# A two-layer mixture kernel: phase B's result rows are added into the output by the store

## The diff under test

Phase A stores its rows (result and residual) to `out`, by token. Phase B's store adds its rows to those in `out` (`compute_op=ALU.add` of the indirect DMA) and goes straight from the tile that ScalarE evicted; the tensor `sums_b`, its filling, its loads and VectorE's addition are gone. Before the first store of phase B, GpSimd waits for all stores of phase A. The rows of the stores (`dest_now`) are made by VectorE for up to four steps at once, where GpSimd made them step by step. In ScalarE's iteration the high part of step i+2 comes ahead of the eviction of step i-2. The record's destination in `rows_a` is now the token, put by ScalarE, as that of `rows_b` was.

```diff
@@ -41,8 +41,7 @@
 PAIRS = 2 * PHASE
 
 XRING, RRING = 6, 8
-ARING, YRING, ORING = 14, 6, 10
-SUMS_BEHIND, FINISH_BEHIND, DEST_AHEAD = 8, 3, 2
+ARING, ORING = 14, 10
 BATCHES = [(0, 4), (4, 8), (8, 12), (12, 15), (15, 19)]
 LAST0 = BATCHES[-1][0]
 
@@ -58,7 +57,26 @@
 PARTS = [0] + [surely_full(BATCHES[b][1]) for b in EARLY_BATCH]
 EARLY = PARTS[-1]
 REST = PHASE - EARLY
-assert YRING * D + (ARING - EARLY) * ROW <= E1 * CTX and ORING * D <= E1 * CTX
+
+
+def dest_groups():
+
+    groups = []
+    for s in range(EARLY, PAIRS):
+        if s == EARLY or s == PHASE or len(groups[-1]) == 4 or s % ARING in (0, EARLY):
+            groups.append([])
+        groups[-1].append(s)
+    return groups
+
+
+GROUPS = dest_groups()
+
+
+def group_of(s):
+    return next(i for i, g in enumerate(GROUPS) if s in g)
+
+
+assert (ARING - EARLY) * ROW <= E1 * CTX and ORING * D <= E1 * CTX
 UP_PIECES = 2 * KB
 PIECES = UP_PIECES + E2
 PIECE0 = 3
@@ -290,25 +305,15 @@
                 rows = slice(row, row + P)
                 sp.dma_start(rows_a[rows, :], fill_a).then_inc(filled, 16)
                 sp.dma_start(rows_b[rows, :], fill_b).then_inc(filled, 16)
-                sp.dma_start(sums_b[rows, :], fill_b[:, 0:D]).then_inc(filled, 16)
-            row_of = {}
+
             def load_pair(s):
                 if s >= ARING:
                     sp.wait_ge(stored[(s - ARING) % ORING], 16 * ((s - ARING) // ORING + 1))
-                row_of[s] = sp.value_load(pair_row[0:1, s:s + 1], min_val=0, max_val=DUMMY)
+                row = sp.value_load(pair_row[0:1, s:s + 1], min_val=0, max_val=DUMMY)
                 rows = rows_a if s < PHASE else rows_b
-                sp.dma_start(pair_slot(s), rows[bass.ds(row_of[s], P), :]).then_inc(pair_landed[s % ARING], 16)
-                if s < PHASE:
-                    del row_of[s]
-
-            def load_sum(s):
-                n = s - PHASE
-                if n >= YRING:
-                    sp.wait_ge(pair_done, s - YRING + 1)
-                sp.dma_start(pair_sum[:, n % YRING, :],
-                             sums_b[bass.ds(row_of.pop(s), P), :]).then_inc(sum_landed[n % YRING], 16)
-
-            sp.wait_ge(filled, 3 * 16 * (NB + 1))
+                sp.dma_start(pair_slot(s), rows[bass.ds(row, P), :]).then_inc(pair_landed[s % ARING], 16)
+
+            sp.wait_ge(filled, 2 * 16 * (NB + 1))
             for part in range(len(EARLY_BATCH)):
                 sp.wait_ge(lists_ready, part + 1)
                 for i in range(RRING):
@@ -319,17 +324,11 @@
             sp.wait_ge(lists_ready, len(EARLY_BATCH) + 1)
             for i in range(RRING):
                 sp.wait_ge(scattered_a[i], 16 * rec_users(i, STEPS))
-            for s in range(EARLY, PAIRS + SUMS_BEHIND):
+            for s in range(EARLY, PAIRS):
                 if s == PHASE:
                     for i in range(RRING):
                         sp.wait_ge(scattered_b[i], 16 * rec_users(i, STEPS))
-                if s < PAIRS:
-                    load_pair(s)
-                if s - SUMS_BEHIND == PHASE:
-                    for i in range(ORING):
-                        sp.wait_ge(stored[i], 16 * ((PHASE - i + ORING - 1) // ORING))
-                if s - SUMS_BEHIND >= PHASE:
-                    load_sum(s - SUMS_BEHIND)
+                load_pair(s)
 
         @block.gpsimd
         def _(pool):
@@ -385,26 +384,22 @@
                 whole, hi, lo = piece(n)
                 nc.gpsimd.tensor_tensor(lo, whole, hi.bitcast(F32), ALU.subtract).then_inc(w2_lo_ready, 1)
 
-            def take_dest(s):
-                if s == EARLY:
-                    pool.wait_ge(surplus_ready, 1)
-                pool.wait_ge(pair_landed[s % ARING], 16 * (s // ARING + 1))
-                at = slice(s - EARLY, s - EARLY + 1)
-                nc.gpsimd.tensor_tensor(dest_now[:, at], pair_meta(s, DEST).bitcast(U32), off_limit[:, at],
-                                        ALU.add).then_inc(dest_taken, 1)
-
             def store(s):
-                if EARLY <= s + DEST_AHEAD < PAIRS:
-                    take_dest(s + DEST_AHEAD)
-                pool.wait_ge(pair_done, s + 1)
-                to, last = (sums_b, XROWS - 1) if s < PHASE else (out, TOKENS - 1)
+                if s < PHASE:
+                    pool.wait_ge(pair_done, s + 1)
+                else:
+                    pool.wait_ge(evicted, s - PHASE + 1)
+                if s == PHASE:
+                    for i in range(ORING):
+                        pool.wait_ge(stored[i], 16 * ((PHASE - i + ORING - 1) // ORING))
                 rows = pair_meta(s, DEST).bitcast(U32)
                 if s >= EARLY:
                     rows = dest_now[:, s - EARLY:s - EARLY + 1]
-                    pool.wait_ge(dest_taken, s - EARLY + 1)
+                    pool.wait_ge(dest_taken, group_of(s) + 1)
                 nc.gpsimd.indirect_dma_start(
-                    out=to, out_offset=bass.IndirectOffsetOnAxis(ap=rows, axis=0),
-                    in_=pair_out[:, s % ORING, :], in_offset=None, bounds_check=last, oob_is_err=False,
+                    out=out, out_offset=bass.IndirectOffsetOnAxis(ap=rows, axis=0),
+                    in_=pair_out[:, s % ORING, :], in_offset=None, bounds_check=TOKENS - 1, oob_is_err=False,
+                    compute_op=ALU.bypass if s < PHASE else ALU.add,
                 ).then_inc(stored[s % ORING], 16)
 
             pool.wait_ge(owners_ready, 1)
@@ -505,8 +500,8 @@
                 sc.wait_ge(rstd2_ready, t1)
                 for at in (0, META + D):
                     nc.scalar.activation(rec[:, s0:s1, at + RSTD], rstd2[:, t0:t1], ACT.Copy)
-                    last = nc.scalar.activation(rec[:, s0:s1, at + MEAN], mean_var2[:, t0:t1, 0], ACT.Copy)
-                last = nc.scalar.activation(rec[:, s0:s1, REC - 1].bitcast(I32), sorted_f[:, 0, t0:t1], ACT.Copy)
+                    nc.scalar.activation(rec[:, s0:s1, at + MEAN], mean_var2[:, t0:t1, 0], ACT.Copy)
+                    last = nc.scalar.activation(rec[:, s0:s1, at + DEST].bitcast(I32), sorted_f[:, 0, t0:t1], ACT.Copy)
                 last.then_inc(stats_put, 1)
 
             def split_hi(n):
@@ -554,10 +549,10 @@
                     ah2(i - 1)
                 if i < PAIRS:
                     gate_silu(i)
+                if i + 2 < PAIRS:
+                    hi2(i + 2)
                 if PHASE <= i - 2 < PAIRS:
                     evict(i - 2)
-                if i + 2 < PAIRS:
-                    hi2(i + 2)
 
             for e in range(E1 - 1):
                 split_ctx_hi(e)
@@ -795,15 +790,14 @@
             def places(b):
                 t0, t1 = BATCHES[b]
                 n = t1 - t0
-                ts, ss = slice(t0, t1), slice(rec_slot(t0), rec_slot(t1 - 1) + 1)
+                ts = slice(t0, t1)
                 dve.wait_ge(rank_ready, b + 1)
                 rank = rank_bank(b)[:, 0:n * 2 * E2].rearrange("p (t c) -> p t c", t=n)
                 step(nc.vector.tensor_tensor(picked[:, 0:n].rearrange("p t m e -> p t (m e)"), rank,
                                              onehot[:, ts].rearrange("p t m e -> p t (m e)"), ALU.mult), route_step)
                 step(nc.vector.tensor_reduce(dest_f[:, 0:n, :], picked[:, 0:n], AX_X, ALU.add), route_step)
-                step(nc.vector.tensor_tensor(dest[:, ts, :], dest_f[:, 0:n, :],
-                                             nowhere[:, ts].unsqueeze(2).broadcast_to([P, n, 2]), ALU.add), route_step)
-                nc.vector.tensor_copy(rec[:, ss, DEST].bitcast(U32), dest[:, ts, 1]).then_inc(dest_ready, 1)
+                nc.vector.tensor_tensor(dest[:, ts, :], dest_f[:, 0:n, :],
+                                        nowhere[:, ts].unsqueeze(2).broadcast_to([P, n, 2]), ALU.add).then_inc(dest_ready, 1)
 
             def early_list(part):
 
@@ -887,11 +881,23 @@
                                              ALU.subtract), do)
                 nc.vector.tensor_scalar(off_limit[:], surplus[:], part_f[:], float(NOWHERE), ALU.is_gt,
                                         ALU.mult).then_inc(surplus_ready, 1)
+                dve.wait_ge(surplus_ready, 1)
 
             def lo2(s):
                 dve.wait_ge(hi2_ready, s + 1)
                 nc.vector.tensor_tensor(xT_lo[:, s % 2, :], p_x[s % 2][:], xT_hi[:, s % 2, :].bitcast(F32),
                                         ALU.subtract).then_inc(lo2_ready, 1)
+
+            def take_dest(group):
+
+                s, n = group[0], len(group)
+                ring, at = (pair_x_early, s % ARING) if s % ARING < EARLY else (pair_x_late, s % ARING - EARLY)
+                col = DEST if s < PHASE else D + DEST
+                steps = slice(s - EARLY, s - EARLY + n)
+                for t in group:
+                    dve.wait_ge(pair_landed[t % ARING], 16 * (t // ARING + 1))
+                nc.vector.tensor_tensor(dest_now[:, steps], ring[:, at:at + n, col].bitcast(U32), off_limit[:, steps],
```

(31 more changed lines are left out.)

## The computation

```python
# layer 1: e = expert of the token's id; Wg = Wu = Wd = ctx[e], 512 x 512
x = x + (silu(ln(x) @ ctx[e].T) * (ln(x) @ ctx[e].T)) @ ctx[e].T
# layer 2: w = softmax scores of the 2 best of 8 experts, 0 elsewhere
n = ln(x)
x = x + sum_e w[e] * ((silu(n @ gate_w[e].T) * (n @ up_w[e].T)) @ down_w[e].T
                      + (n @ lora_A[e].T) @ lora_B[e].T)
```

## Where the time went without the edit

| what | before |
|---|---|
| median of 3 runs | 329.67 us |
| the profiled execution: its time, its span | 329.54 us, 327.8 us |
| busy over the span: TensorE, VectorE, GpSimd, ScalarE | 84%, 75%, 53%, 45% |
| stretch 280 to 290 us (phase B): TensorE, VectorE, ScalarE, GpSimd busy of 10 us | 10.00, 8.17, 7.56, 6.91 us |
| the same stretch: share of the DMA engines, rate, granted TensorE clock | 0.84, 267 GB/s, 1.00 |
| stretch 240 to 250 us (phase A): TensorE, VectorE, ScalarE, GpSimd busy | 10.00, 9.31, 6.36, 5.65 us |
| indirect stores: to `sums_b`, to `out` | 22, 22 |
| loads of `sums_b` by SyncE | 22 of 256 KB |

### Profiler output for the unedited kernel

The page is one execution under the profiler, slowest core; times in us unless marked ns, Lnnn a source line. Parts: engine busy times, 40 slices in busy tenths (PEclk is TensorE's granted clock), DMA queues, the critical chain, the costliest instruction groups (busy, mean ns, idle before and its releaser), DMA issues. The chain is left out here.

```text
span 327.8 us, 6243 instructions
## 1 busy us (share of the span) xinstructions
PE 274.6 (84%) x1629; PEld 234.4 (72%) x1629; DVE 244.7 (75%) x741; ACT 146.9 (45%) x345; POOL 173.8 (53%) x211
## 2 busy tenths in 40 slices
PE   0678999999999999995999495959999999999400
PEld 0556888888788878884888494749999988888300
DVE  8695777789868987898389688738999867888700
ACT  4433344445334433443243232335666677777400
POOL 4768344433787378526622705445555416775860
PEclk9999999999999999997899858598999999999855
DMA  7555999811421144103330532777577278899320
GB/s 277 187 180 135 319 297 380 285 34 34 148 99 34 32 161 152 43 2 129 130 97 2 178 115 105 230 244 217 164 234 199 81 216 309 265 318 328 122 88 0
DMA packets 26193, 53.85 MB, mean 164 GB/s; under 512 B 4635, under 2 KB 8731, under 8 KB 25568
## 3 DMA queue, kind: packets, MB, share of 16 engines
q1 hardware_dynamic: 18080, 31.61, 31.8%
q0 software_dynamic: 8080, 21.84, 18.6%
HBM read 30.26 MB, written 27.90 MB: 177 GB/s over the span
## 5 line engine op out<-in xcount | busy, mean ns | idle before, releaser
L480 ACT ACTIVATE aT_hi<-p_aT 128x512 fp32r<-128x512 f32 x19 | 11.4, 598 | 59.9 <-PE p_aT L1039 50.5
L405 POOL DMA_INDIRECT out<-pair_out,dest_now x22 | 21.8, 993 | 21.6 <-POOL dest_now L393 10.5
L1113 PE MATMUL p_y<-ctx_hi,aT_hi 128*128 x76 | 32.6, 429 | 0.3 <-ACT aT_hi L480 0.3
L351 POOL DMA_INDIRECT xin<-x,gather_row x19 | 20.2, 1064 | 21.0 <-DVE rec L730 17.0
L1113 PE MATMUL p_h<-ctx_hi,xT_hi 128*128 x72 | 30.0, 416 | 1.4 <-ACT xT_hi L476 1.4
L1114 PE MATMUL p_y<-ctx_lo,aT_hi 128*128 x76 | 30.9, 406 | 0.0
L373 POOL DMA_INDIRECT rows_a<-rec,dest x19 | 18.9, 993 | 22.4 <-DVE rec L806 17.7
L1114 PE MATMUL p_h<-ctx_lo,xT_hi 128*128 x72 | 28.4, 395 | 0.0
L358 POOL TENSOR_TENSOR rstd<-var_eps,neg_half 128x1 f32<-128x1 f32 x19 | 12.6, 664 | 24.0 <-DVE var_eps L699 23.9
L405 POOL DMA_INDIRECT sums_b<-pair_out,dest_now x16 | 15.9, 995 | 16.8 <-DVE pair_out L920 16.8
L535 ACT ACTIVATE gate<-t 128x64 f32<-128x64 f32 x44 | 11.3, 257 | 28.5 <-DVE t L900 19.4
(11 more groups left out here) (257 smaller groups left out, 849.4 us busy)
## 6 DMA issues: line engine op xcount, KB each, us to landing
pair_sum<-sums_b SPq DMA_DIRECT2D x22, 256.0 KB
whole<-ctx_t SPq DMA_DIRECT2D x4, 1024.0 KB, 6.1
pair_x_late<-rows_b SPq DMA_DIRECT2D x14, 258.0 KB
pair_x_early<-rows_a SPq DMA_DIRECT2D x12, 258.0 KB, 3.6
pair_x_late<-rows_a SPq DMA_DIRECT2D x10, 258.0 KB
whole<-w_up SPq DMA_DIRECT2D x4, 576.0 KB, 6.7
rows_a<-pair_x_early SPq DMA_DIRECT2D x8, 258.0 KB
rows_b<-pair_x_early SPq DMA_DIRECT2D x8, 258.0 KB
```

Source lines behind the costliest of these rows:

```text
L351: nc.gpsimd.indirect_dma_start(out=xin[:, r % XRING, :], out_offset=None, in_=x, in_offset=bass.IndirectOffsetOnAxis(ap=gather_row[:, r:r ...
L405: nc.gpsimd.indirect_dma_start(out=to, out_offset=bass.IndirectOffsetOnAxis(ap=rows, axis=0), in_=pair_out[:, s % ORING, :], in_offset=Non ...
L1113: nc.tensor.matmul(to, hi(i), w_hi(i), start=(i == 0), stop=False)
```

## Expected

Phase B was taken as bound by a ScalarE-VectorE loop, with stores piling up at the end: 329.7 - 4 - 8.1 + 1 + 0.8 = 319.4 us, range 315 to 327 us.

## Measured

The edit saved 3.1% of the run time.

The kernel takes 319.21 us after the change, median of 10 runs (318.07 to 321.35), against 329.79 us for the kernel before, median of 10 runs (328.25 to 333.44). The ratio is 0.9692, with a 95% interval of 0.9662 to 0.9721: 3.1% faster.

The account below looks back on a forecast made before the run.

Parts of the forecast that it names:

- The pace of phase B: Phase B's ScalarE-VectorE loop: high part ahead of eviction cuts a step from 2.45 to 2.20-2.30 us, gaining 4 us.
- The end: Last stores: the last call starts right after ScalarE's last eviction and ends near 309.6 us, 8.1 us earlier.
- GpSimd's small addition for the row numbers: At the kernel's end: it stands 3.28 us while VectorE adds, and stores pile up behind it.
- The step that was mis-sized: Adding store's call on GpSimd in phase B: 0.97 us, fitting a step of 2.2 us, so no backlog forms.
- The costs that were set against it: Losses in the sum: 1 us for the last adding store's landing, 0.8 us for VectorE's grouped row numbers.
- the landing of the last adding store: Kernel's end: adding stores must read their target rows; 1 us allowed, an estimate no profile row supports.
- VectorE's grouped rows in phase A: Row numbers made by VectorE in groups cost phase A under 1 us; 0.8 us in the sum.
- The risk that was named: Phase B: adding stores of about 3 us, 22 of them, set the pace; ends near 337 us; slower by over 2%: 0.08.
- The wait for phase A's stores: Before phase B's first adding store: all phase A stores must finish, which ten output tiles should cover.

## Review

### Why the prediction was right, and where a step of it was not

The forecast was 319.4 us and 319.21 was measured, but the terms behind it were not all of the right size, part of the cause of one was wrong, and the sum came so close by luck.

**The main cause of the measured outcome** is that VectorE's addition of phase A's sums is gone. The kernel before with the order and the grouped rows of the change took 325.55 us; leaving out VectorE's addition from it, with all stores and loads kept, took it to 319.36 us, the time of the whole change, while leaving out 16 of the 22 loads of those sums in its place left it at 325.25 us. The five additions that VectorE did in a row at the end held GpSimd for 3.3 to 3.5 us, and five or six store calls, 1.28 to 1.39 us apart, were then still to come, so the last call ended 8.5 to 9.2 us after the last eviction. After the change it ends 4.3 us after it. Of the 6.2 us, the call that stood is 2.5 (3.45 us in place of 0.97); the other 3.7 are by estimate the lag, since the additions ran three steps behind the evictions. No run separates these two.

**The pace of phase B: right.** The prediction said that the eviction ahead of the high part made ScalarE and VectorE's loop 2.45 us long, that the new order would bring it to 2.20 to 2.30 us, and that this gives 4 us. The loop now takes 2.17 us and the stretch from step 22 to step 41 is 4.04 us shorter in the profiled execution. The new order alone, on the kernel before, gave 3.3 us of it and brought the time to 326.35 us; the old order put back into the changed kernel cost 5.2 us (324.40 us). VectorE's addition was not in this loop's way, as the old order shows, in which the loop takes 2.45 us even without it.

**The end: the right direction, too large, and with part of the cause wrong.** The prediction said that "GpSimd's small addition for the row numbers" stood for 3.28 us beside VectorE's additions, that moving it and removing the addition behind the eviction would let the last call start right after the eviction, and that this gives 8.1 us. Measured were 4.87 us up to the end of the last call, and 0.70 us behind it. That VectorE's additions held GpSimd was right. Two things were off:

- Moving the row numbers brings nothing by itself: with that alone the kernel took 329.38 us (ratio 0.9994, 0.9966 to 1.0023), because the store's call then stood for 3.45 us in the small addition's place. And with the rows back on GpSimd in the changed kernel it took 319.61 us, no slower. The small addition and the store's call were held alike; the cause was on VectorE.
- The step that was mis-sized is the call. The prediction took 0.97 us for an adding store's call from the plain ones; it takes 1.55 us and calls come 1.86 us apart. The last five evictions come closer together than that, 1.7 us and less, so a queue of calls forms and ends 4.3 us behind the last eviction where 1.0 was forecast. With plain stores in the changed kernel the calls took 0.97 us again and the last ended 2.3 us behind. So 2.0 of the 3.3 us too many are the longer call. The other 1.3 us stood there with plain stores too: the last two evictions took 1.48 us together, and the two calls behind them come 1.28 us apart, which the prediction did not count.

**The costs that were set against it: too high.** 1 us was allowed for the landing of the last adding store. From the end of the last call to the end of the span it is 9.38 us with adding stores and 10.08 before, and from the last call's start 10.93 and 11.05 us: no later landing shows. 0.8 us was allowed for VectorE's grouped rows in phase A; with them alone the kernel was not slower (329.38 us, ratio 0.9994). These 1.8 us of cost, and the end's 2.5 us that did not come (8.1 forecast, 5.6 measured), nearly cancel. That the sum was so close is luck.

**The risk that was named did not come true.** An adding store was to set the pace if it took longer than a step. It takes 1.86 us of GpSimd's time against a step of 2.18. The wait for phase A's stores held the first one back to 265.09 us in the profile, 3.1 us after its eviction ended, and GpSimd had caught up by 280 us; as forecast, the ten output tiles covered it, for no step of phase B took more than 2.41 us.

### What to carry to other kernels

When an instruction takes far longer than its like at one place only, look at what the other engines do in that very stretch before the instruction is blamed or moved: its neighbour may stand there instead, as the store's call did here. In a software pipeline that runs out, the engine that lags behind does its last steps in a burst, and whatever depends on that engine or is held by it waits for the whole burst. Here an addition of 0.68 us a step was worth 6.2 us, and it was at the end that the time went. And within an engine's fixed order, the operation that others wait for goes ahead of the one that only empties a buffer: that cost no work and brought 3.2 us in the kernel before and 5.2 us in the changed one.

### What the hardware showed that was not expected

- **An indirect store's call on GpSimd stands while VectorE adds two tiles of on-chip memory (SBUF).** 3.45 us against 0.97, beside five additions of together 3.09 us, in the three kernels that had grouped rows and the addition; GpSimd did not get in between the five. The Trainium skill, "SBUF — State Buffer", section "Who interferes with whom", says that a VectorE instruction with two inputs in SBUF contends with a GpSimd instruction that reads SBUF: the trace agrees. In the kernel before, the small addition of row numbers took 0.22 us beside VectorE's scaling of a result, which reads only one tile from SBUF (the first two lines), 0.68 beside one addition of two SBUF tiles that took 0.68 us itself (the next two), and 3.28 beside the burst. The same section infers that such an instruction leaves the generation of descriptors alone; the call that stood for 3.45 us, and the same call in 0.97 us without the additions, speak against that for an indirect store. Here the measurement decides. Whether the generation of descriptors was held, or the reading of the row numbers from SBUF, no run shows.

```profile
240.36 0.74 DVE L920 SCALAR_TENSOR_TENSOR pair_out<-p_y,pair_x_late 128x512 f32<-128x512 f32 x1
240.60 0.22 POOL L393 TENSOR_TENSOR dest_now<-pair_x_early,off_limit 128x1 uint32<-128x1 uint32 x1
...
301.66 0.68 DVE L926 TENSOR_TENSOR pair_out<-pair_out,pair_sum 128x512 f32<-128x512 f32 x1
301.71 0.68 POOL L393 TENSOR_TENSOR dest_now<-pair_x_late,off_limit 128x1 uint32<-128x1 uint32 x1
...
306.75 3.08 DVE L926 TENSOR_TENSOR pair_out<-pair_out,pair_sum 128x512 f32<-128x512 f32 x5
```

- **An adding indirect store costs GpSimd more, not the landing.** 1.55 us of call against 0.97 for 128 rows of 2 KB. The DMA engines are also busier for the same bytes: the queue of the indirect DMAs moved 21.84 MB in both kernels, with 25.5% of the engines' span in place of 18.6%; with plain stores in the changed kernel it was 18.9%. From 280 to 290 us the engines' share was 1.06 at 229 GB/s with adding stores, against 0.55 at 174 GB/s with plain stores in the changed kernel.
